# Softmax attention: maxima and scores issued in twos instead of one by one

### Which function is being tuned?

```python
def _L0_ffn_ref(x, Wq, Wk, Wv, Wo, w_ln1, w_ln2, Wr, Wg, Wu, Wd):
    ...
    xn = _rmsnorm(x, w_ln1)
    q = (xn @ Wq.T).reshape(b, s, NUM_HEADS, HEAD_DIM)
    k = (xn @ Wk.T).reshape(b, s, NUM_HEADS, HEAD_DIM)
    v = (xn @ Wv.T).reshape(b, s, NUM_HEADS, HEAD_DIM)
    scale = 1.0 / np.sqrt(HEAD_DIM)
    attn = jnp.einsum('bqhd,bkhd->bhqk', q, k) * scale
    causal = jnp.tril(jnp.ones((s, s), bool))
    attn = jnp.where(causal[None, None], attn, -jnp.inf)
    attn = jax.nn.softmax(attn, axis=-1)
    h = jnp.einsum('bhqk,bkhd->bqhd', attn, v).reshape(b, s, hid)
    x = residual + h @ Wo.T
    ...

x = L0_attn_x
x = _layernorm(x + _L0_attn_ref(x, ...), axis=-1)
x = _layernorm(x + _L0_ffn_ref(x, ...), axis=-1)
return x
```

### What was edited?

Within ORDER each two "takes" stand together, and each two "scores" behind them. Nothing else is changed: the number of places, the point at which each pair of places is reached, the banks and the sizes are as they were.

```diff
-ORDER = ("takes", "scores", "takes", "scores", "takes", "scores", "takes", "scores", "add", "values0", "values1",
-         "sums", "takes", "scores", "takes", "scores", "takes", "scores", "takes", "scores")
+ORDER = ("takes", "takes", "scores", "scores", "takes", "takes", "scores", "scores", "add", "values0", "values1",
+         "sums", "takes", "takes", "scores", "scores", "takes", "takes", "scores", "scores")
```

### What did one profiled run look like?

One profiled execution on the slowest core, in us unless ns is written; L12 is line 12 of the kernel. 1 busy time (PEld: TensorE's weight loads), 2 busy tenths in 40 slices (PEclk: granted clock), 3 DMA queues, 4 the chain that ended last, 5 costly groups with the idle time before them and its releaser, 6 DMA issues. The chain is left out here.

```text
span 1899.3 us, 30818 instructions
## 1 busy us (share of the span) xinstructions
PE 1728.3 (91%) x10258; PEld 1249.5 (66%) x10260; DVE 985.1 (52%) x2148; ACT 739.4 (39%) x1378; POOL 719.7 (38%) x782
## 2 busy tenths in 40 slices
PE   6999996998899999999999685899999999999991
PEld 5888885997444544444443364687887877878780
DVE  5666565223777687686782287324244144141414
ACT  3222323331345555555566343324234144141411
POOL 2512222232355767677677465122212122121210
PEclk9999997999789999999999898899999999999996
DMA  6111112666112222123122184425252452424215
GB/s 223 51 50 47 37 46 86 215 202 187 38 52 52 55 68 74 40 74 75 35 74 72 59 226 124 156 34 161 35 164 61 138 161 38 160 46 153 34 28 188
DMA packets 126917, 181.24 MB, mean 95 GB/s; under 512 B 30714, under 2 KB 64250, under 8 KB 126682
## 3 DMA queue, kind: packets, MB, share of 16 engines
q1 hardware_dynamic: 86944, 100.30, 17.5%
q10 hardware_dynamic: 23994, 53.52, 8.0%
q0 software_dynamic: 15888, 26.31, 7.5%
HBM read 127.97 MB, written 52.09 MB: 95 GB/s over the span
## 5 line engine op out<-in xcount | busy, mean ns | idle before, releaser
L1358 ACT ACTIVATE sa_probs<-sa_psS 128x512 f32<-128x512 f32 (+3 forms) x640 | 310.5, 541 | 267.1 <-PE sa_psS L1311 127.8
L1401 POOL TENSOR_TENSOR sa_pair_sum<-sa_probs 128x512 f32<-128x512 f32 (+2 forms) x320 | 336.0, 1063 | 97.2 <-ACT sa_probs L1358 86.0
L1288 PE MATMUL sa_psM<-stack_k,stack_q 96*128 96x512 f32 (+3 forms) x640 | 275.6, 446 | 19.1 <-DVE sa_piece_max L1437 9.4
L1437 DVE TENSOR_REDUCE sa_piece_max<-sa_psM 128x1 f32<-128x512 f32 x384 | 248.7, 680 | 78.7 <-PE sa_psM L1288 77.7
L1307 PE MATMUL sa_psS<-stack_q,stack_k 97*128 97x512 f32 (+3 forms) x640 | 242.2, 387 | 9.3 <-ACT sa_probs L1358 4.1
L1288 PEld LDWEIGHTS sa_psM<-stack_k,stack_q 96*128 96x128 f32 x640 | 126.5, 201 | 124.6 <-DVE sa_piece_max L1437 54.3
L2207 DVE TENSOR_TENSOR ex_inner<-ex_gate,ex_psU 128x512 f32<-128x512 f32 x72 | 49.2, 687 | 218.6 <-PE ex_psU L215 216.3
L2006 POOL DMA_INDIRECT ex_share<-shares_dram,ex_done_ids x35 | 34.7, 991 | 314.3 <-DMA ex_done_ids<-ids_dram 306.9
L1307 PEld LDWEIGHTS sa_psS<-stack_q,stack_k 97*128 97x128 f32 x640 | 124.6, 195 | 37.7 <-ACT sa_probs L1358 16.4
L1433 DVE CUSTOM_DVE_ANT_0 sa_masked<-sa_psM,mask 128x128 bf16<-128x128 f32 (+3 forms) x256 | 120.9, 481 | 45.1 <-PE sa_psM L1288 42.3
L2211 DVE TENSOR_TENSOR ex_innerT_lo<-ex_psT,ex_innerT_hi 128x512 fp32r<-128x512 f32 x72 | 46.3, 685 | 187.7 <-ACT ex_innerT_hi L2131 187.5
(11 more groups left out here) (257 smaller groups left out, 3523.5 us busy)
## 6 DMA issues: line engine op xcount, KB each, us to landing
raw_g<-L_ffn_WgT_in ACTq DMA_DIRECT2D x7, 2048.0 KB
raw_u<-L_ffn_WuT_in ACTq DMA_DIRECT2D x7, 2048.0 KB
raw_d<-L_ffn_WdT_in ACTq DMA_DIRECT2D x7, 2048.0 KB
stack_k<-k_hi_dram SPq DMA_DIRECT2D x48, 128.0 KB
stack_q<-q_hi_dram SPq DMA_DIRECT2D x96, 64.0 KB
la_x<-L_attn_x_in SPq DMA_DIRECT2D x16, 256.0 KB, 2.8
la_x_res<-L_attn_x_in SPq DMA_DIRECT2D x16, 256.0 KB, 2.8
x_dram<-la_x SPq DMA_DIRECT2D x16, 256.0 KB, 2.0
```

The costliest lines, as they stand in the source:

```text
L1288: ins = nc.tensor.matmul(bank[:, 0:width], q_st[own][j][0:R, tile * P:(tile + 1) * P], k_st[own][j][0:R, p * QB:p * QB + width], start=Tru ...
L1358: nc.scalar.activation(probs[i % 2][j][:, r, first:QB], psS[u % NB][:, first:QB], ACT.Exp, scale=SCALE).then_inc(probs_ready, 1)
L1401: nc.gpsimd.tensor_tensor(pair_sum[i % 2][j][:, both:QB], probs[i % 2][j][:, 0, both:QB], probs[i % 2][j][:, 1, both:QB], ALU.add).then_in ...
L1437: nc.vector.reduce_max(piece_max[:, j, t, p:p + 1], psM[at % TAKES % NB][:, 0:width], AX_X).then_inc(max_taken, 1)
```

### What were the times without the change?

| | before |
|---|---|
| time, median of 3 runs | 1906.92 us (1897.48 to 1908.54) |
| the profiled execution's own time | 1901.05 us |
| its span | 1899.3 us |
| PE busy (matmuls) | 1728.3 us, 91% |
| DVE busy | 985.1 us, 52% |
| ACT busy | 739.4 us, 39% |
| POOL busy | 719.7 us, 38% |
| first to last score on TensorE | 480.1 to 1067.1 us |

### What was predicted before the run?

It took VectorE's row maxima, 680 ns each with three banks, to close each stretch while TensorE is nearly full. One added score, 14 us in all, on 1906.9 us gave 1921 us, range 1902 to 1936 us.

### What happened to the run time?

The kernel now needs 1.2% more time.

The changed kernel takes 1928.74 us (median of 4 runs, 1927.03 to 1929.86) against 1907.73 us for the kernel before (4 runs). The ratio is 1.0122 with a 95% interval of 1.0091 to 1.0152: it is slower, by 21 us.

What follows compares the result with a forecast made beforehand.

Steps and rivals of the forecast that it cites:

- The eighth maximum starts at the same moment in both orders: At the end of a stretch: the eighth maximum waits until VectorE has reduced the fifth, unchanged because VectorE runs without a gap.
- One score more behind it, 0.24 us, in three quarters of 80 stretches, 14 us: Behind the eighth maximum: two scores instead of one, 0.24 us per waiting stretch, at most 19 us, counted as 14 us.
- ScalarE has time to spare, so nothing is put down for it: At ScalarE: its first score comes 0.24 us later, then two at once; no cost counted.
- VectorE gets its second maximum earlier and pays the score back: Stretches beginning with a short masked maximum: VectorE finishes the fifth 0.24 us earlier, giving about 1904 us; no separate chance.

### Why was the prediction right, and what it left out?

The prediction was 1921 us, slower by 14 us; it came out at 1928.74 us, slower by 21 us and inside the range of 1902 to 1936 us. It had given the better chance, 0.58, to a change of less than 1%, and 0.36 to what came, slower by over 1% (1.2%, 0.9 to 1.5 by the interval).

The main cause of the loss is that TensorE's order now has one score more behind the last maximum that waits for VectorE. TensorE goes through its list in order, VectorE gives the bank back at the same moment as before, and all that stands behind this maximum comes after that moment. A stretch, here and below, is what TensorE does between one block of values and sums and the next: about eight maxima and eight scores. In one stretch followed through, the eighth maximum got its bank 4.22 us after the first before the change and 4.23 us after it, and the stretch ended at 4.89 and at 5.13 us. Over 47 stretches that ran at the full clock in both traces, the last maximum started 1.9 us earlier in sum, and the time behind it grew by 14.1 us. With this part of the change alone (twos only at the end of a stretch) the kernel took 1917.2 us against 1903.4 us, ratio 1.0069, and the median undisturbed stretch (one at the full clock in both traces) grew by 0.23 us. Without any twos, but with the last score computed twice, it took 1919.2 us.

Step by step:

- "The eighth maximum starts at the same moment in both orders": right, as above. VectorE did run without a gap in that stretch, but its chain is not of 680 ns reductions alone: a reciprocal of 0.94 us stands in it, before the change and after it.
- "One score more behind it, 0.24 us, in three quarters of 80 stretches, 14 us": right in kind and size. The part by itself measured 13 us (1.0069 of 1903.4 us, 9 to 17 us by the interval). That three quarters fit is in part luck. The reason given was narrow scores and maxima that don't wait, yet 47 of 48 undisturbed stretches grew by 0.09 us or more. The stretches that don't pay are others: the eleven after the first changed by -0.6 us together, and the last nine have no maxima, which leaves 59 of 80 without the first. And in some stretches the last maximum that waits is the sixth and not the eighth; there the twos in the middle do the same thing. With twos everywhere but at the end, such a stretch has four scores and not three behind that maximum, and takes 2.11 us from it to the values against 1.77 us.
- "ScalarE has time to spare, so nothing is put down for it": wrong, and with it the silence on the earlier twos. With twos everywhere but at the end the kernel still took 1915.25 us, ratio 1.0052 (1.0033 to 1.0070). Part of it is the sixth maximum just told of. Part is ScalarE: in a stretch where it also copies values and sums, it started 0.24 us later, had 0.24 us more gaps, and the stretch grew by 0.48 us, twice the predicted score. The later start alone (twos only at the beginning) cost at most 0.2 us a stretch, in few stretches, and the kernel took 1907.85 us, with no difference from 1903.43 us clear of noise.
- The two parts of the change, twos at the end and twos elsewhere, don't add up stretch by stretch: in 44 of 45 undisturbed stretches the change costs what the larger part alone costs. About half of the growth, 6.0 of 11.8 us, lies where the twos at the end are the larger part, and 5.8 us where the others are.
- The clock isn't in the sum. It was 0.9525 on average against 0.9566, worth some 7 of 24 us by the spread within each kernel; about 17 us are left at equal clock, by this estimate, for the 14 that were predicted. That the change lowers the clock is likely but open: its 4 executions are all at 0.952 or 0.953, where 2 of 28 of the kernel before are, and neither part of the change alone lowers the mean (0.9565 and 0.9570).
- "VectorE gets its second maximum earlier and pays the score back": this way out didn't happen. None of the 48 undisturbed stretches got shorter by more than 0.01 us. In the stretch followed through, VectorE started its reductions 0.53 us after the first maximum before the change and 0.54 us after it, and the second maximum was there in time in either order.

The reverse brought nothing as it was tried. With no score at all behind the last maximum the kernel took 1909.7 us and not the 1890 to 1897 us expected. The time behind the last maximum did shrink, by 12.1 us over 54 stretches, but the last maximum started 11.6 us later. In one stretch followed through, two scores stood ahead of the second maximum, VectorE idled for 0.21 us before it, and the last maximum started 4.86 us after the first and not 4.57 us. The waits of scores for ScalarE's banks also rose, from 16.4 to 39.0 us; what share of the delay they have is open.

### What carries over to other kernels?

Where an in-order engine waits for banks that a slower one gives back, look for the last instruction that waits before the stage changes, and count the work behind it that doesn't depend on it. That work belongs ahead of the wait, where it is hidden; grouping in twos moved one matmul of 0.24 us to the wrong side in nearly every stretch that has maxima. But look at where the moved work lands as well. Put ahead of the second maximum, a second score starved the slower engine at the start of its chain and delayed the last wait. In the kernel ordered so, 12.1 us were gained behind the last maximum and 11.6 us lost ahead of it, a part of them in this way.

### What was not expected of the hardware?

The same kernel gives executions that lie a per cent apart together with their mean clock: with twos only at the beginning of a stretch, 1894.9 us at 0.962 and 1914.2 us at 0.953. The number of low spells (times in which TensorE is granted half its clock) between 570 and 1070 us was 1, 9, 6, 5, 4, 5 and 3 in the one profile of each of the seven kernels, and such counts can mislead: the kernel with the last score computed twice has 5 in its profile against 1 before, and yet a mean clock of 0.9560 against 0.9566 over whole executions. A difference below half a per cent between two such kernels therefore says little before their clocks are compared.
